# Full-size mask products, a loaded transpose of adj, and weight scales without GpSimd, in a fused graph and expert layer

## What was changed

It makes sel, m16 and mt16 128 partitions or columns wide, filled up with zeros. It loads adj transposed by the host as a second array, compares that on VectorE to get ht16, and gets the degrees by products of h16 with a column of ones. It finds the largest weight by a TensorE transpose of the partitions' maxima, a reduction and a diagonal on VectorE, and a product with ones. It reorders the first graph on every engine, and puts a1_part(g, 0) ahead of finish on VectorE in all graphs.

```diff
-        sel = sb("sel", [2 * NE, NE, P], F16)
+        sel = sb("sel", [P, NE, P], F16)
-        m16 = sb("m16", [P, CT, 2 * NE], F16)
-        mt16 = sb("mt16", [2 * NE, C], F16)
+        m16 = sb("m16", [P, CT, P], F16)
+        mt16 = sb("mt16", [P, C], F16)
 # sync: the loads of beta, gamma and w2 ahead of adj; adjt behind w1 and b1; in body:
                     sp.dma_start(adjin[:, :, :], adj[g + 1].rearrange("(t p) e -> p t e", p=P)).then_inc(adj_in, 16)
+                    sp.wait_ge(ht_made, g + 1)
+                    sp.dma_start(adjtin[:, :, :], adjt[g + 1].rearrange("(t p) c -> p t c", p=P)).then_inc(adjt_in, 16)
 ...
                     sp.wait_ge(xn_dn, 4 * g + 4)
                     sp.dma_start(xb[:, :, :], xn[:, :, :]).then_inc(xn_kept, 16)
+                if conv and not ffn:
+                    sp.wait_ge(vb_dn, 1)       # the three stores of vbias, ahead of xb<-xn before
 # gpsimd
-            def largest(s_mag, cols, s_max):
-                gp.wait_ge(s_mag, 1)
-                nc.gpsimd.partition_all_reduce(pmax[:, cols], mags[:, cols], P, RMAX).then_inc(s_max, 1)
-            largest(a_mag, slice(W1, W1 + 1), a_max)
-                if conv and not ffn:
-                    largest(b_mag, slice(W2, VB + 1), b_max)
-                if conv:
+                if conv and ffn:
                     add_x(g)
                 if conv:
                     for t in range(CT):
                         root(hstat, hmv, hve, hrs, hnm, hnb, hrs_st, g, 16, 4 * t, slice(t, t + 1), 4, t + 1)
+                    if not ffn:
+                        add_x(g)
+                        prep_x(g + 1)
                     add_b2(g)
-                if conv and not ffn:
-                    prep_x(g + 1)
-                    largest(c_mag, slice(EX, RW + 1), c_max)
 # scalar
-                    for k in range(CT):
-                        act.wait_ge(ht_rdy, 4 * g + k + 1)
-                        af(ht16[:, k, :], bank[HT_BANK[k]][:, 0:256].bitcast(F16), ACT.Copy,
-                           accum_out=deg[:, k:k + 1]).then_inc(ht_cp, 1)
-                af(mt16[:, :], bank[MT_BANK][0:2 * NE, 0:256].bitcast(F16), ACT.Copy).then_inc(mt_cp, 1)
+                af(mt16[:, :], bank[MT_BANK][:, 0:256].bitcast(F16), ACT.Copy).then_inc(mt_cp, 1)
 # vector
+            def prep_ht(g):
+                dve.wait_ge(adjt_in, 16 * g + 16)
+                TS(ht16[:, :, :], adjtin[:, :, :], 0.0, None, ALU.not_equal).then_inc(ht_made, 1)
+            def largest(s_turn, cols, i, s_top):
+                n = cols.stop - cols.start
+                dve.wait_ge(s_turn, 1)
+                done(v.reduce_max(top[0:n, i:i + 1], bank[5][0:n, P * i:P * i + P], X))
+                TS(topd[0:n, i, 0:n], ident[0:n, 0:n], top[0:n, i:i + 1], None, ALU.mult).then_inc(s_top, 1)
-                    degrees(g, 0)
+                    degrees(g)             # all four tiles at once, from bank[DEG_BANK]
                 if ffn:
                     stats_x1(f, 1)
                 if conv:
-                    degrees(g, 1)
+                    if ffn:
+                        prep_ht(g)
 ...
+                if conv:
+                    a1_part(g, 0)
                 if late:
                     finish(q, (0, 1), not ffn, not (isinstance(g, int) and g == 2))
                 if conv:
-                    a1_part(g, 0)
+                    a1_part(g, 1)
                 if late:
                     finish(q, (2, 3), not ffn, False)
-                if conv:
-                    a1_part(g, 1)
 # tensor
+            def turn_mags(s_mag, cols, i, s_turn):
+                pe.wait_ge(s_mag, 1)
+                nc.tensor.transpose(bank[5][0:cols.stop - cols.start, P * i:P * i + P], mags[:, cols],
+                                    ident[:, :]).then_inc(s_turn, 1)
+            def spread_max(s_top, n, i, s_max):
+                pe.wait_ge(s_top, 1)
+                mm(bank[5][:, 384 + 8 * i:384 + 8 * i + n], ones4[0:n, :], topd[0:n, i, 0:n],
+                   start=True, stop=True).then_inc(s_max, 1)
-                    ins = nc.tensor.transpose(bank[MT_BANK][0:2 * NE, 0:256].bitcast(F16)[:, P * t:P * t + P],
+                    ins = nc.tensor.transpose(bank[MT_BANK][:, 0:256].bitcast(F16)[:, P * t:P * t + P],
                                               m16[:, t, :], ident16[:, :])
-                        for c in range(CT):
-                            ins = nc.tensor.transpose(bank[HT_BANK[k]][:, 0:256].bitcast(F16)[:, P * c:P * c + P],
-                                                      h16[:, c, P * k:P * k + P], ident16[:, :])
-                        ins.then_inc(ht_rdy, 1)
+                    for e in range(CT):
+                        for k in range(CT):
+                            ins = mm(bank[DEG_BANK][:, DEG][:, e:e + 1], h16[:, k, P * e:P * e + P], one16[:, :],
+                                     start=(k == 0), stop=(k == CT - 1))
+                    ins.then_inc(deg_rdy, 1)
-                    pe.wait_ge(ht_cp, 4 * g + 4)
+                    pe.wait_ge(ht_made, g + 1)
```

More of the change, by code:

```diff
@@ L99, in build @@
         pmax = sb("pmax", [P, 8], F32)
+        top, topd = sb("top", [4, 3], F32), sb("topd", [4, 3, 4], F32)
+        ones4 = sb("ones4", [4, P], F32)
         pw = sb("pw", [P, 8], F32)
@@ L125, in build @@
         xb = sb("xb", [P, CT, D], F32)
-        deg, dmax, be = (sb(n, [P, CT], F32) for n in ("deg", "dmax", "be"))
+        dmax, be = (sb(n, [P, CT], F32) for n in ("dmax", "be"))
         dsum, dclip, drec, dn, dna, dnb = (sb(n, [P, CT], F32) for n in ("dsum", "dclip", "drec", "dn", "dna", "dnb"))
@@ L165, in build @@
         tables, wp_dn, a_max, b_max, c_max = (sem(n) for n in ("tables", "wp_dn", "a_max", "b_max", "c_max"))
+        a_turn, b_turn, c_turn, a_top, b_top, c_top = (
+            sem(n) for n in ("a_turn", "b_turn", "c_turn", "a_top", "b_top", "c_top"))
         table_set, a_abs, b_abs, c_abs, a_hi, b_hi, c_hi = (
@@ L182, in build @@
         e_rdy = sem("e_rdy")
-        ht_cp, a1_hi, relu_dn, hn_dn, hnt_hi, u_hi, x2_dn, sq_dn, xn_dn = (
-            sem(n) for n in ("ht_cp", "a1_hi", "relu_dn", "hn_dn", "hnt_hi", "u_hi", "x2_dn", "sq_dn", "xn_dn"))
+        a1_hi, relu_dn, hn_dn, hnt_hi, u_hi, x2_dn, sq_dn, xn_dn = (
+            sem(n) for n in ("a1_hi", "relu_dn", "hn_dn", "hnt_hi", "u_hi", "x2_dn", "sq_dn", "xn_dn"))
         a2_hi, v_hi, xt_hi, ct_hi = (sem(n) for n in ("a2_hi", "v_hi", "xt_hi", "ct_hi"))
@@ L188, in build @@
         silu_dn = sem("silu_dn")
-        h_made, xs_lo, xstat, lg_dn, arg_dn, mask_dn = (
-            sem(n) for n in ("h_made", "xs_lo", "xstat", "lg_dn", "arg_dn", "mask_dn"))
+        h_made, ht_made, xs_lo, xstat, lg_dn, arg_dn, mask_dn = (
+            sem(n) for n in ("h_made", "ht_made", "xs_lo", "xstat", "lg_dn", "arg_dn", "mask_dn"))
         d_step = sem("d_step")
@@ L225, in _ @@
             sp.dma_start(xin[:, :, :], x[0]).then_inc(x_in, 16)
+            for dst, src in ((bet[:, :], beta), (gam[:, :], gamma),
+                             (w2f[:, :, :], w2t.rearrange("(k p) f -> p k f", p=P))):
+                sp.dma_start(dst, src).then_inc(b_in, 16)
             sp.dma_start(adjin[:, :, :], adj[0].rearrange("(t p) e -> p t e", p=P)).then_inc(adj_in, 16)
@@ L229, in _ @@
                 sp.dma_start(dst, src).then_inc(a_in, 16)
-            for dst, src in ((gam[:, :], gamma), (bet[:, :], beta),
-                             (w2f[:, :, :], w2t.rearrange("(k p) f -> p k f", p=P))):
-                sp.dma_start(dst, src).then_inc(b_in, 16)
+            sp.dma_start(adjtin[:, :, :], adjt[0].rearrange("(t p) c -> p t c", p=P)).then_inc(adjt_in, 16)
             for dst, src in (
@@ L259, in body @@
                     sp.dma_start(xb[:, :, :], xn[:, :, :]).then_inc(xn_kept, 16)
+                if conv and not ffn:
+                    sp.wait_ge(vb_dn, 1)
+                    for part in range(3):
+                        sp.dma_start(vbias[32 * part:32 * part + 1, :], vbparts[:, part, :]).then_inc(vb_row, 16)
                 if ffn:
@@ L281, in _ @@
             nc.gpsimd.memset(vbias[:, :], 0.0).then_inc(tables, 1)
-            gp.wait_ge(tables, 11)
+            nc.gpsimd.memset(m16[:, :, :], 0.0).then_inc(tables, 1)
+            nc.gpsimd.memset(one16[:, :], 1.0).then_inc(tables, 1)
+            gp.wait_ge(tables, 14)
             for m in (ident16, ident):
@@ L321, in _, with split_w @@
             ALL = slice(0, CT)
+            def split_w():
+                gp.wait_ge(wrow_in, 16)
+                nc.gpsimd.tensor_copy(wparts[:, :, :, 0], wf[:, :, :]).then_inc(wp_dn, 1)
+                gp.wait_ge(wp_dn, 1)
+                tt(wr1[:, :, :], wf[:, :, :], wparts[:, :, :, 0], ALU.subtract).then_inc(wp_dn, 1)
+                gp.wait_ge(wp_dn, 2)
+                nc.gpsimd.tensor_copy(wparts[:, :, :, 1], wr1[:, :, :]).then_inc(wp_dn, 1)
+                gp.wait_ge(wp_dn, 3)
```

(120 more changed lines are left out.)

68 lines of the change are left out of this document (23 added, 45 removed).

## The program it belongs to

```python
def hypergraph_conv(x, adj, W, b):                     # x (16, 512, 256), adj (16, 512, 512)
    H = (adj != 0); w = adj[:, 0, :]
    Dn = 1 / (H @ w) ; Be = 1 / H.sum(axis=1)          # 0 where not positive
    m = Be[:, :, None] * einsum('nce,nch->neh', H, x @ W.T)
    return Dn[:, :, None] * einsum('nce,neh->nch', H, m) + b

def gnn(x):                                            # 256 -> 512 -> 256
    h = layer_norm(relu(hypergraph_conv(x, adj, W1, b1)), gamma, beta)
    return hypergraph_conv(h, adj, W2, b2) + x

def ffn(x):                                            # 4 experts, the best 2 by x @ router_w + router_b
    mask = softmax of the two largest logits, 0 elsewhere
    h = silu(einsum('td,edh->teh', x, expert_w) + expert_b)
    y = x + einsum('te,teh->th', mask, h) @ out_w + out_b
    return norm_w * y / sqrt(mean(y * y) + 1e-6)

x = x + gnn(layernorm(x))
x = x + ffn(layernorm(x))
```

## Baseline

| | |
|---|---|
| device time, median of 3 | 806.66 us |
| the profiled execution: its own time, its span | 805.45 us, 803.9 us |
| TensorE busy (matmuls) | 735.4 us, 91% |
| VectorE busy | 647.8 us, 81% |
| ScalarE busy | 509.5 us, 63% |
| GpSimd busy | 259.8 us, 32% |
| chain that ended last | PE 85%, issue 4%, DVE 4%, ACT 3%, POOL 2% |
| DMA | 87.01 MB, mean 108 GB/s |

### Its profile

How to read it: one execution, slowest core, us unless ns; L and a number is a source line. 1 busy time by engine, 2 the same in 40 slices (tenths; PEclk the granted TensorE clock), 3 DMA queues, 4 the chain that set the end, 5 groups by cost and what they waited for, 6 DMA issues and landing times.

```text
span 803.9 us, 16572 instructions
## 1 busy us (share of the span) xinstructions
PE 735.4 (91%) x5584; PEld 488.2 (61%) x5584; DVE 647.8 (81%) x1551; ACT 509.5 (63%) x1024; POOL 259.8 (32%) x638
## 2 busy tenths in 40 slices
PE   3537899999999999999999999999999999999782
PEld 2325467584857667584847667584848567584631
DVE  3627688888898988888898988888898989878652
ACT  4244676768575766767575766768575767766431
POOL 4031333424151424324151524324150524333211
PEclk9959899999999999999999999999999999999985
DMA  8123335535271735545271725545261825434131
GB/s 276 50 34 115 86 79 158 105 133 111 67 189 26 190 71 157 104 137 114 71 174 26 201 60 157 104 146 113 77 159 26 209 52 163 72 104 80 53 53 26
DMA packets 32264, 87.01 MB, mean 108 GB/s; under 512 B 4080, under 2 KB 4976, under 8 KB 32240
## 3 DMA queue, kind: packets, MB, share of 16 engines
q0 software_dynamic: 11520, 33.56, 25.1%
q1 hardware_dynamic: 20720, 53.14, 18.3%
HBM read 53.13 MB, written 16.78 MB: 87 GB/s over the span
## 4 chain that ended last, share of the span: by engine, by line
PE 85%; issue 4%; DVE 4%; ACT 3%; POOL 2%; DMA 1%; SPq 0%; POOLq 0%; ACTq 0%; DVEq 0%
PE bank L1025 17%; PE bank L1027 16%; PE bank L1026 16%; PE bank L1103 6%; PE bank L1102 6%; PE bank L1155 4%; PE bank L1070 4%; PE bank L1156 3%; PE bank L1122 3%; PE bank L1124 3%; PE bank L1063 3%; PE bank L1178 2%; PE bank L1078 1%; PE bank L1166 1%; PE bank L1051 1%
## 5 line engine op out<-in xcount | busy, mean ns | idle before, releaser
L445 ACT ACTIVATE silu<-bank,ebcol,ksc 128x512 f32<-128x512 f32 x128 | 98.8, 772 | 60.2 <-PE bank L1027 57.9
L1025 PE MATMUL bank<-xth,ewh 128*128 128x512 f16 x256 | 98.2, 384 | 1.4 <-DVE ewl L667 1.4
L376 POOL TENSOR_TENSOR yme<-yms,epsrms 128x4 f32<-128x4 f32 (+1 forms) x17 | 3.2, 189 | 296.9 <-ACT ysq L480 296.9
L1026 PE MATMUL bank<-xtl,ewh 128*128 128x512 f16 x256 | 97.8, 382 | 0.0
L1027 PE MATMUL bank<-xth,ewl 128*128 128x512 f16 x256 | 97.6, 381 | 0.0
L1026 PE MATMUL bank<-w2l,hnth 128*128 128x256 f16 x256 | 70.2, 274 | 0.0
L1025 PE MATMUL bank<-w2h,hnth 128*128 128x256 f16 x256 | 70.2, 274 | 0.0
L1027 PE MATMUL bank<-w2h,hntl 128*128 128x256 f16 x256 | 70.1, 274 | 0.0
L1155 PE MATMUL bank<-xsh,h 128*128 128x256 f16 x256 | 60.9, 285 | 4.4 <-DVE xsl L647 2.6
L458 ACT ACTIVATE hn<-r,hnb,hrs 128x512 f32<-128x512 f32 x64 | 51.4, 803 | 21.0 <-POOL hnb L319 21.0
L764 DVE SCALAR_TENSOR_TENSOR hntl<-bank,hnth 128x512 f16<-128x512 f32 x64 | 44.1, 690 | 22.0 <-ACT hnth L463 21.5
(11 more groups left out here) (195 smaller groups left out, 2101.6 us busy)
## 6 DMA issues: line engine op xcount, KB each, us to landing
adjin<-adj SPq DMA_DIRECT2D x16, 1024.0 KB, 5.3
xin<-x SPq DMA_DIRECT2D x16, 512.0 KB, 7.0
xb<-xn SPq DMA_DIRECT2D x16, 512.0 KB, 4.8
xb<-x POOLq DMA_DIRECT2D x16, 512.0 KB, 8.7
xb<-b POOLq DMA_DIRECT2D x16, 512.0 KB, 5.4
out<-x SPq DMA_DIRECT2D x16, 512.0 KB, 4.0
x2o<-ob SPq DMA_DIRECT2D x16, 512.0 KB, 5.6
x2o<-x POOLq DMA_DIRECT2D x16, 512.0 KB, 4.6
```

Source lines behind the costliest of these rows:

```text
L445: af(silu[:, i % 4, :], bank[E_BANK[i]][:, :], ACT.Silu, bias=ebcol[:, i:i + 1], scale=ksc[:, 2:3]).then_inc(silu_dn, 1)
L1025: mm(outp, lh, rh, start=first, stop=False)
L1026: mm(outp, lh, rl, start=False, stop=False)
```

## Expected

TensorE was taken to bound the kernel over nearly its whole length, except the start. 806.7 - 18 (start) - 16 (mask products) - 4 (transposes of h) = 768.7 us; predicted 768 us, range 752 to 786.

## Measured

The kernel now needs 4.4% less time.

| | before | after |
|---|---|---|
| device time, median | 805.36 us (4 runs) | 769.61 us (769.38 to 771.66, 4 runs) |
| ratio to before, 95% interval | | 0.9556 (0.9516 to 0.9596) |
| span of the profiled execution | 803.9 us | 770.1 us |
| TensorE busy | 735.4 us, 91% | 714.9 us, 93% |
| VectorE busy | 647.8 us, 81% | 653.1 us, 85% |

The kernel became 35.75 us faster by the medians, 33.8 us by the two profiled spans. The last row of the table splits the spans: 18.4 us were gained ahead of the first mask product, 14.9 us between the first and the last (677.2 us against 662.3, fifteen graphs), and 0.5 us behind it. In the middle of the kernel a graph, from its first mask product to that of the next, takes 45.01 us before and 43.97 us after; only the first such stretch after is longer, 45.46 us, with waits of 0.7 and 0.4 us for the router's mask (m, mt).

What follows compares the result with a forecast made beforehand.

Steps and rivals of the forecast that it cites:

- the start: In the first graph, about 15 us of TensorE's 19.21 us idle go; earlier product and third all-reduce give 3: 18 us.
- the mask products: Narrow mask products and transposes break TensorE's step five times in each of 16 graphs, 0.21 us each: 16 to 17 us.
- the transposes of h: Products with a column of ones replace 256 transposes (17.9 us of TensorE); half counted, 0.5 us a graph, 4 us.
- an earlier first product: Before graph 1, an earlier first product and the third all-reduce together may give 3 us more.
- The other side that the forecast feared: Comparison and later a1l cost TensorE 1.5 us net in 15 graphs, start gives only 10: 819 us; slower, chance 0.03.

## Review

### Why the prediction was nearly right in its sum, and where a step of it failed

The forecast was 768 us, in three terms: 18 us at the start, 16 us from the mask products, 4 us from the transposes of h. The kernel took 769.61 us. Two terms came as forecast, the third did not. That the sum still came within 2 us is in part chance: the first two came out a little higher (18.4 and 16.7 us), and the kernel before measured 805.36 us, not the 806.66 that the sum began with.

**The main cause: the start, 18.4 us, and the narrow mask products, 16.7 us.** Both are measured, the first by the traces of before and after (first mask product at 102.6 and 84.2 us), the second by a run in which the masks alone were made full size. Of the 18.4 us, 14.1 are the earlier transposes of hn, behind GpSimd's earlier root (13.8 of them come with the accumulation into xb moved and nothing else), and 3.85 lie in the stretch of the third all-reduce.

**The start.** The forecast said that GpSimd's root of the row statistics stood behind an all-reduce and behind an accumulation into xb, and that TensorE's idle time of 19.21 us would fall by 15. It fell to 3.47 us, by 15.7. How the two hold-ups share it, the forecast had left open. With the accumulation alone moved behind the roots, the transposes of hn began 13.8 us earlier; with the all-reduces alone replaced by copies, 10.9 us earlier; with the whole change, 14.1. They do not add up, because either of them hides part of the other. Behind an all-reduce GpSimd did nothing ahead of its next ordinary operation for 7.16 us in the run with the accumulation moved, and for 9.25 us (here behind the DMA issue of the accumulation) and 9.3 us in the kernel before; without the all-reduces it followed at once. Near the start of each of these times, and 5.6 us ahead of the third all-reduce, the trace has a pair of MODIFY_POOL_CONFIG of at most 0.34 us on GpSimd's sequencer. In the kernel before that pair ran only behind the wait for xb, at 39.0 us, and with the accumulation moved at 27.5 us: so the two hold-ups had followed one another. The Trainium skill, GPSIMD Engine Reference, section Instruction dispatch, says that the first call of a freshly loaded GpSimd routine pays a code load of about 6 us that no instruction of the profile shows. The 5.6 us from the pair to the third all-reduce agree with that; the way back, to an ordinary operation, measured more, 7.2 to 9.5 us from the pair.

That the weights' maxima went to TensorE and VectorE was not what gained at the first two of the three: with these two all-reduces put back in the new order the kernel took 768.69 us, as much as without them. There the dead time falls into a wait for the statistics. The third paid: without any all-reduce in the old order, the stretch from B3's first product of the first graph to the experts' first took 17.68 us instead of 22.94, and the kernel after keeps 3.85 us of that (19.09 us); the second comparison stands in this stretch too, and with it cut to one column the stretch took 17.34 us. In the new order the third all-reduce was not put back by itself. The forecast had put 3 us on this and on an earlier first product; the opening in fact ends later, the wait for hn starting at about 33.1 us instead of 31.5.

**The mask products.** The forecast took 0.21 us for each break of the step, five in each of 16 graphs, 16 to 17 us. With the full-size masks alone, on the kernel before, the time from the first mask product to the last fell by 16.7 us, and a mask product takes the ordinary step. What the narrow product lost, the weight loads show: those of the 8-row product and of the one behind it started only with their products, where a full-size product's are loaded a step of 0.21 us ahead. The Trainium skill, TensorEngine Tiling (Array Packing), section Key Properties, says that a change of the tiling mode drains TensorE. The trace is in keeping with that: around the 8-row product 0.63 us pass where two steps take 0.43, and the 128-row product keeps to the step. That the 8-row product changed the mode, and that a drain fills the 0.2 us, no row names.

**The step that failed: the transposes of h.** The forecast counted 4 us as gained by products with a column of ones, half of what TensorE saved. Measured, nothing was gained. With the transposes put back in all graphs but the first, and with them VectorE's old order of a1l, the kernel took 767.71 us, against 769.61 in the kernel after, and the intervals of their ratios to the kernel before overlap (0.9494 to 0.955, 0.9516 to 0.9596); a graph in the middle took 43.87 us against 43.97, so about 0.1 us is lost in each. TensorE does save: from its first use of the new h16 to A1 it takes 0.41 us instead of 1.17. But all of it is given back within the same 10 us, at two waits for VectorE: 0.30 us for a1l (the low part of A1, which A2 needs) and 0.51 us for xtl (the low part of the transposed x, which the router needs). VectorE was busy for 9.41 of the 10.12 us from the first use of h16 to the experts in the kernel before, and for 9.94 of 10.16 in the kernel after. The chain of waits tells the same: VectorE's share of it rose from 4% to 23%, and with the transposes put back it is 4% again.

The wait for a1l is the second comparison's. With the comparison cut to one column (the later graphs' own transposed mask is left out) that wait went, a graph in the middle took 43.63 us, 0.34 less, and the kernel 764.36 us. The wait for xtl stayed, so it is not the comparison's; nor is it ScalarE's, whose first half of xth is ready 1.23 us behind the start of x's transposes in the kernel before and after. VectorE comes to xtl 1.26 us behind that start in the kernel before, but 1.81 in the kernel after and 1.84 with the comparison cut. Since a1l was put ahead of finish, VectorE has both halves of finish (yf, 0.87 us each) to do between the first half of a1l and xtl, and not one; behind them stand the statistics of the next graph's x (xbn, 1.40 us). In the stretch of the last graph, where no next graph's statistics are made, VectorE comes to xtl after 1.27 us in the kernel after as well, and that wait is gone. So what VectorE does ahead of xtl makes the wait; that the changed order is the part of it that was added is read from the timelines, and no run changed the order alone. The forecast had seen the comparison ahead of a1l and still let half of the gain through. What it had not looked at was xtl, the next wait in the same stretch, and VectorE's 93% there; its average of 81% over the span says nothing of that.

The other side that the forecast feared, the comparison and a1l costing more than the mask products gave, did not come: comparison and order cost what the transposes had cost, and about 0.1 us a graph more.

**The pieces and the whole.** The sum of the pieces, 18.4 and 16.7 less 1.8 (660.5 us between the mask products with wide masks alone, 662.3 in the kernel after; 1.5 of it in the first stretch, 43.99 us against 45.46) and 0.5 at the end, is the 33.8 us between the spans; the medians give 35.75, and the interval of the ratio, 32.5 to 39 us, holds both. Why GpSimd's dead time behind an all-reduce is 7.16 us in one place and 9.3 in others stays open; the DMA engines were busy for 0.04 of the short one and for 0.33 and 0.85 of the two long ones in the kernel before, but no run changed that alone.

### What to carry to other kernels

In a stream of full-size matmuls, look at the step from start to start around a product with few rows or columns; where it loses 0.2 us, zeros up to 128 can be cheaper than the narrow product; here they gave 16.7 us. Before moving work from TensorE to VectorE, take the busy time of both in that stretch alone: at 9.4 of 10.1 us there was no room for 1.2 us more. And follow what VectorE has to do ahead of each result that TensorE waits for: an operation of 0.87 us moved ahead of xtl cost 0.5 us a graph, by the timelines. Where an engine issues in order, see first whether something that can wait stands ahead of what is waited for; here moving one DMA issue gave 10.1 us by itself, and in the whole new order two of the three all-reduces cost nothing.

### What was not expected of the hardware

An all-reduce of 0.37 us on GpSimd cost 5.82 us ahead of it, the third time, and 7.16 to 9.3 us behind it, while the timeline shows three such operations of under 0.4 us each. Gaps named "issue", or laid to a producer that had long been done, tell of it, and so do the pairs of MODIFY_POOL_CONFIG that GpSimd's sequencer runs at their start.

The gain at the start was not the same at every place: with the accumulation moved, the transposes of hn began 13.8 us earlier and the first mask product 10.8 us, since the experts' products in between ran at a granted clock of 0.77 (12.39 us) and not at 1.00 (9.62 us). A difference of 2 to 3 us between two kernels can be the clock in one stretch, and the windows view shows which.
